# Small attentions of a hybrid layer stack: requests, maxima and stores in another order, and TensorE products without a use in four places

## The diff under test

The list `order` is rebuilt: a turn follows two pieces after the last piece of its round, wherever that falls, rather than at fixed places behind the value products; 0.8 of the first pair's columns come before the first scores, and pieces may run up to 1.95 pairs ahead. SyncE issues the stacking of the second and third pair before the first maxima are moved, and always one pair earlier than before. It moves the maxima of pair + 3 before it stores a pair, and stores both halves of a pair in one go (the last pair apart). Products without a use ("keep_busy", 128 by 320 columns each) are added behind the projections (70, 45 and 105 of them), behind each wide piece of the first rounds (2), and around a spread at the end (12 and 6).

```diff
-PIECES_AHEAD = 1.8
+PIECES_AHEAD, TURN_BEHIND = 1.95, 2
+BUSY_UNTIL_STACK = {"mha": 70, "mqa": 45, "mla": 105}
+BUSY_AT_PIECE = 2
...
# small_projections, mla, end of the TensorE program
+                pe.wait_ge(swapped.sem, swapped.at(2))
+                keep_busy(k, BUSY_UNTIL_STACK[kind])
...
# small_projections, mha and mqa, end of the TensorE program
+                if kind == "mha":
+                    pe.wait_ge(by_act.sem, by_act.at(2))
+                keep_busy(k, BUSY_UNTIL_STACK[kind])
...
# small_attention_stage
-    order, n = [], 0
+    order, n, open_rounds = [], 0, []
...
     def emit_pieces(up_to):
         nonlocal n
-        made = []
         while n < len(pieces) and lead[n] < up_to:
             order.append(("piece", n))
-            made += [("turn", ends[n])] if n in ends else []
+            if n in ends:
+                open_rounds.append((n, ends[n]))
             n += 1
-        return made
-
-    first_round = lead[min(ends) + 1]
-    late = emit_pieces(first_round)
-    emit_pieces(lead[min(ends) + 1 + ring])
-    order += late
-    emit_pieces(first_round + 0.75 * (per_turn - first_round))
+            if open_rounds and n > open_rounds[0][0] + TURN_BEHIND:
+                order.append(("turn", open_rounds.pop(0)[1]))
+        if n == len(pieces) and open_rounds and lead[n] < up_to:
+            order.append(("turn", open_rounds.pop(0)[1]))
+
+    emit_pieces(0.8 * per_turn)
+    cold_pieces = n
     order += [("scores", (g, u)) for g in range(ahead) for u in range(2)]
-    late = emit_pieces(per_turn)
+    emit_pieces(per_turn)
...
-               N - ahead: [("inverse", 1), ("spread", (1, 1)), ("project", (2, (0, 1))), ("inverse", 2), ("project", (3, (0, 1))),
+               N - ahead: [("inverse", 1), ("spread", (1, 1)), ("inverse", 2), ("project", (2, (0, 1))), ("project", (3, (0, 1))),
...
     for g in range(0, N, ahead):
-        soon = []
         for a in range(2 * ahead):
             if g + ahead + a // 2 < N:
                 order.append(("scores", (g + ahead + a // 2, a % 2)))
-            if g == 0 and a == 3:
-                order += late
-                late = []
-            soon += emit_pieces(quota(g, 0.3 + 0.7 * (a + 1) / (2 * ahead)))
+            emit_pieces(quota(g, 0.3 + 0.7 * (a + 1) / (2 * ahead)))
         order.append(("values", (g, g + 1)))
-        order += late + soon + outputs.get(g, [])
-        late = emit_pieces(quota(g + ahead, 0.3))
+        order += outputs.get(g, [])
+        emit_pieces(quota(g + ahead, 0.3))
...
                     piece(m)
+                    if m < cold_pieces and pieces[m][4] > BANK // 2:
+                        keep_busy(k, BUSY_AT_PIECE, bank=0)
...
+                    if m == (1, 1):
+                        keep_busy(k, 12, bank=0)
                     spread_inverse(*m)
+                    if m == (1, 1):
+                        keep_busy(k, 6, bank=0)
...
# copy_half on ScalarE
-                act.wait_ge(stored[c].sem, stored[c].at(pair * 64))
+                act.wait_ge(stored[pair % 2].sem, stored[pair % 2].at(64 * (pair // 2)))
...
# end of a round on VectorE, before the row maxima of both blocks are joined in mx
                 if m in ends:
                     _, first, stop = rounds[ends[m]]
+                    dve.wait_ge(turned.sem, turned.at(ends[m]))
...
# SyncE
-            def store(pair, c):
+            def store(pair, c=None):
...
             stack(1)
+            stack(2)
             for r in range(2):
                 move_maxima(r)
-            stack(2)
+            stack(3)
...
-            store(0, 0)
             move_maxima(2)
-            stack(3)
+            stack(4)
             for pair in range(pairs - 2):
-                if pair:
-                    store(pair, 1)
                 move_maxima(pair + 3)
-                stack(pair + 4)
-                store(pair, 0 if pair else 1)
-            store(pairs - 2, 1)
-            store(pairs - 2, 0)
+                store(pair)
+                stack(pair + 5)
+            store(pairs - 2)
             store(pairs - 1, 1)
             sp.wait_ge(inv.sem, inv.at(2))
             store(pairs - 1, 0)
```

More of the change, by code:

```diff
@@ L740, in small_attention_stage @@
                 order.append(("scores", (g + ahead + a // 2, a % 2)))
-            if g == 0 and a == 3:
-                order += late
-                late = []
-            soon += emit_pieces(quota(g, 0.3 + 0.7 * (a + 1) / (2 * ahead)))
+            emit_pieces(quota(g, 0.3 + 0.7 * (a + 1) / (2 * ahead)))
         order.append(("values", (g, g + 1)))
-        order += late + soon + outputs.get(g, [])
-        late = emit_pieces(quota(g + ahead, 0.3))
-    assert n == len(pieces) and not late
+        order += outputs.get(g, [])
+        emit_pieces(quota(g + ahead, 0.3))
+    assert n == len(pieces) and not open_rounds
     use, uses = 0, {}
@@ L943, in inverse_of @@
                 first, stop = ((0, HALF), (HALF, P), (HALF, P))[event]
-                dve.wait_ge(stored[1].sem, stored[1].at(64 * (pairs // 2, pairs, pairs)[event]))
-                dve.wait_ge(stored[0].sem, stored[0].at(64 * (pairs // 2, pairs - 1, pairs)[event]))
+                dve.wait_ge(stored[0].sem, stored[0].at(64 * (pairs // 4, pairs // 2, pairs // 2)[event]))
+                dve.wait_ge(stored[1].sem, stored[1].at(64 * (pairs // 4, pairs // 2, pairs // 2 + 1)[event]))
                 if event == 2:
@@ L1009, in move_maxima @@
                                 .then_inc(moved.sem, 16)
-            def store(pair, c):
-                sp.wait_ge(copied.sem, copied.at(nth_copy[pair, c] + 1))
-                cols = slice(c * BANK, (c + 1) * BANK)
+            def store(pair, c=None):
+                halves = slice(0, 2) if c is None else slice(c, c + 1)
+                sp.wait_ge(copied.sem, copied.at(max(nth_copy[pair, half] for half in range(halves.start, halves.stop)) + 1))
                 for u in range(2):
@@ L1016, in store @@
                     at = h % (H // C) * HD
-                    sp.dma_start(ot[at:at + HD, h // (H // C), cols], ob[row:row + HD, c, :]).then_inc(stored[c].sem, 16)
-                    sp.dma_start(sums[h * NT + 4 * c:h * NT + 4 * c + 4, :], ob[row + HD:row + HD + 1, c, :].rearrange("a (r t) -> a r t", t=P))\
-                        .then_inc(stored[c].sem, 16)
+                    cols = slice(halves.start * BANK, halves.stop * BANK)
+                    sp.dma_start(ot[at:at + HD, h // (H // C), cols], ob[row:row + HD, halves, :].rearrange("p c t -> p (c t)"))\
+                        .then_inc(stored[pair % 2].sem, 16)
+                    sp.dma_start(sums[h * NT + 4 * halves.start:h * NT + 4 * halves.stop, :],
+                                 ob[row + HD:row + HD + 1, halves, :].rearrange("a c (r t) -> a (c r) t", t=P)).then_inc(stored[pair % 2].sem, 16)
             def stack(pair):
@@ L1064, in small_attention_stage @@
         copied.base += 2 * pairs
-        for c in range(2):
-            stored[c].base += 64 * pairs
+        stored[0].base += 64 * (pairs // 2)
+        stored[1].base += 64 * (pairs // 2 + 1)
 def small_attention(k, kind):
```

## The program it belongs to

```python
def _L0_attn_a_ref(x, Wq, bq, Wk, bk, Wv, bv, Wo, bo):        # mha
    q = jnp.einsum('btc,hcd->bhtd', x, Wq) + bq[None, :, None, :]
    k = jnp.einsum('btc,hcd->bhtd', x, Wk) + bk[None, :, None, :]
    v = jnp.einsum('btc,hcd->bhtd', x, Wv) + bv[None, :, None, :]
    scores = jnp.einsum('bhtd,bhsd->bhts', q, k) * scale
    probs = jax.nn.softmax(scores + causal, axis=-1)
    y = jnp.einsum('bhts,bhsd->bhtd', probs, v)
    return y.transpose(0, 2, 1, 3).reshape(Bn, Tn, H * D) @ Wo + bo

x = x + mha(layernorm(x))
x = x + moe(layernorm(x))
x = x + shifted_attention(layernorm(x))
x = x + moe(layernorm(x))
x = x + mqa(layernorm(x))
x = x + mla_block(x)
x = x + differential_attention(layernorm(x))
x = x + mla_block(x)
```

## Baseline

| what | value |
|---|---|
| time, median of 3 (lowest to highest) | 2804.91 us (2800.39 to 2815.7) |
| time of the profiled execution | 2803.46 us |
| span in its trace | 2801.7 us |
| PE busy | 2473.4 us (88%) |
| DVE busy | 1552.2 us (55%) |
| ACT busy | 1038.6 us (37%) |
| POOL busy | 702.0 us (25%) |
| mean granted TensorE clock | 0.932 |

### Its profile

How to read it: one execution, slowest core, us unless ns; L and a number is a source line. 1 busy time by engine, 2 the same in 40 slices (tenths; PEclk the granted TensorE clock), 3 DMA queues, 4 the chain that set the end, 5 groups by cost and what they waited for, 6 DMA issues and landing times. The chain is left out here.

```text
span 2801.7 us, 36019 instructions
## 1 busy us (share of the span) xinstructions
PE 2473.4 (88%) x11974; PEld 1521.5 (54%) x11974; DVE 1552.2 (55%) x4128; ACT 1038.6 (37%) x2022; POOL 702.0 (25%) x902
## 2 busy tenths in 40 slices
PE   6897899979899998899958867989999999968989
PEld 3234677634788885777622332255566666732255
DVE  6767233366577678233467647845535363547844
ACT  2463122223444443122214622631455363623621
POOL 2123577600000003477611230200112121230200
PEclk8898999989999999999968986999999999986989
DMA  4331355520000001355621021101100000021101
GB/s 141 116 132 53 105 159 167 180 64 30 16 12 13 16 11 47 106 160 161 183 76 40 18 79 53 45 23 43 33 8 18 8 18 8 1 79 52 45 23 43
DMA packets 100196, 180.83 MB, mean 65 GB/s; under 512 B 28384, under 2 KB 53488, under 8 KB 99386
## 3 DMA queue, kind: packets, MB, share of 16 engines
q1 hardware_dynamic: 76914, 119.62, 14.3%
q0 software_dynamic: 18432, 44.11, 5.4%
q10 hardware_dynamic: 4680, 14.94, 1.4%
HBM read 133.76 MB, written 52.53 MB: 66 GB/s over the span
## 5 line engine op out<-in xcount | busy, mean ns | idle before, releaser
L898 ACT ACTIVATE e<-ps 128x1024 f32<-128x1024 f32 (+3 forms) x384 | 296.3, 810 | 330.4 <-PE ps L815 329.5
L795 PE MATMUL ps<-ks,qs 96*128 96x512 bf16 (+3 forms) x768 | 256.7, 381 | 100.5 <-DMA ks<-scratch_k_parts 61.7
L916 DVE CUSTOM_DVE_ANT_0 ps<-ps,mask 128x128 f32<-128x128 f32 (+3 forms) x512 | 243.8, 505 | 65.2 <-PE ps L795 65.1
L782 POOL TENSOR_SCALAR_AFFINE_SELECT e<-e 128x256 f32<-128x256 f32 x256 | 106.2, 419 | 569.0 <-ACT e L898 568.3
L1469 PE MATMUL ps<-expert_w_in,xt 128*128 128x352 f32 x768 | 239.7, 462 | 0.0
L815 PE MATMUL ps<-qs,ks 99*128 99x512 bf16 (+3 forms) x768 | 212.9, 342 | 22.2 <-DMA qs<-neg 16.2
L1430 POOL DMA_INDIRECT scratch_expert_out<-y,to_row x192 | 200.9, 1047 | 89.6 <-issue 54.5
L795 PEld LDWEIGHTS ps<-ks,qs 96*128 96x128 bf16 x768 | 71.6, 101 | 277.0 <-DVE raw L916 92.4
L1118 POOL DMA_INDIRECT rows<-scratch_expert_in,from_row x192 | 186.8, 973 | 95.3 <-issue 43.3
L834 PE MATMUL ps<-e,v 128*17 128x512 f32 (+3 forms) x1536 | 189.8, 511 | 3.1 <-issue 1.3
L918 DVE TENSOR_REDUCE raw<-ps 128x1 f32<-128x512 f32 x256 | 175.8, 687 | 20.5 <-PE ps L795 17.2
(11 more groups left out here) (290 smaller groups left out, 4623.1 us busy)
## 6 DMA issues: line engine op xcount, KB each, us to landing
expert_w_in<-in_expert_w_in SPq DMA_DIRECT2D x64, 352.0 KB, 3.7
scratch_expert_out<-zero ACTq DMA_DIRECT2D x24, 512.0 KB, 3.8
expert_w_out<-in_expert_w_out SPq DMA_DIRECT2D x64, 176.0 KB
choices<-scratch_expert_out SPq DMA_DIRECT2D x10, 1024.0 KB, 6.4
qs<-scratch_q_parts SPq DMA_DIRECT2D x152, 64.0 KB, 2.2
scratch_q_parts<-q SPq DMA_DIRECT2D x18, 256.0 KB
ks<-scratch_k_parts SPq DMA_DIRECT2D x24, 192.0 KB, 3.0
w<-in_diff_w SPq DMA_DIRECT2D x4, 1027.0 KB, 4.8
```

The lines of the kernel that those rows point to most:

```text
L795: nc.tensor.matmul(ps[:, at:at + w], qs[0:ROWS, h * T + i * P:h * T + (i + 1) * P], keys, start=True, stop=True).then_inc(ready.sem, 1)
L898: nc.scalar.activation(e[:, g % e_ring, :, 0:w], k.ps[:, bank:bank + 2, 0:w], ACT.Exp).then_inc(e_ready.sem, 1)
L916: nc.vector.tensor_tensor_reduce(bank, bank, mask[:, BANK - w:BANK], 1.0, -3.0e38, ALU.add, ALU.max, best).then_inc(freed.sem, 1)
```

## Expected

VectorE was taken to bound the first 21.6 us, then two DMA waits and products at a clock of about 0.63. 8.5 us in each of three attentions (about 25) plus 6 in mqa made 31 us: 2774 us, range 2745 to 2803.

## On the chip

The kernel now needs 1.4% less time.

The changed kernel takes 2764.66 us (median of 4 runs, 2762.37 to 2770.11) against 2806.26 us before: ratio 0.9856, 95% interval 0.9841 to 0.9872, about 40 us faster.

A forecast was written before the change was run, and what follows sets the result against it.

The forecast's parts named there:

- two DMA waits, 8 us in each of three attentions, go because SyncE stacks earlier and moves before it stores: Start of mha and both mla attentions: waits of 4.28 us (third pair's stack) and 3.76 us (moved maxima) vanish, 8.0 us.
- the third pair's stack, now ahead of the first maxima, delays the first scores by 6.5 us: Before the first scores: stack waits for the second's landing (2.5 us), then issues for 4.1 us; scores about 6.5 us later.
- a filled prologue keeps the clock up and saves 6 us of TensorE's work in each start: After the first stretch: TensorE's 8.22 and 9.03 us at clocks 0.64 and 0.62 need about 11 us at full clock.
- turns and a warmer end give 1 us in each attention: Turns placed behind their rounds, together with a warmer clock at the attention's end, may give 1 us.
- mqa gains 6 us: The mqa attention: a stack is only three DMAs, so nothing is delayed; gain put at 6 us.

## Looking back

### Why the prediction was right, and where its steps were wrong

The forecast was 2774 us, faster by 31 us; the kernel takes 2764.66 us, faster by 40 us. Direction and range held, in part by luck: the gain did not come from where it was placed, the largest cause was put at a part of 1 us for each attention, and terms that were too large made up for it.

**Main cause.** The new list of work is what makes the kernel faster. With the list alone in the kernel before (SyncE's program old, no products without a use) it took 2775.07 us against 2803.46, ratio 0.9899 (0.988 to 0.9919), about 28 of the 40 us. With the products added to it, SyncE's program still old, it was 0.9861, as much as the full change (0.9856). The new requests of SyncE were not tried without the new list, so what they would give alone is open. The turns in the list (TensorE's transposes of a round's row maxima, which VectorE then negates and SyncE moves under the queries) now stand two pieces behind the end of their rounds. Two effects are seen:

- The second round's turn came 17 pieces behind its round, and SyncE's queue stood still for it with the third pair's stack behind. With the turn 2 pieces behind, the moves of the maxima were over 8 us earlier (70.82 against 78.81 us, both with SyncE's old program and the products without a use) and the wait for the third pair's keys was gone. Moving this one turn gave about 6 us (ratio 0.9978, 0.9963 to 0.9992).
- Later turns stood right behind the value products and with no piece between round and turn; a round of the second mla took 15.41 us, with the new list 14.78 us. TensorE's wait ahead of the turn stayed (0.57 us, then 0.64 us); its wait of 0.41 us behind it, for VectorE's negation, went. In the profiled executions of the list alone and of the kernel before, the last seven eighths of the value products (each attention's 49th to last of 384) took 9.9 us less in all four attentions together.

These two make about 16 of the 28 us. The remainder is not separated, and neither is what moved the 9.9 us: the list also lets pieces run 1.95 instead of 1.8 pairs ahead, which was not tried alone. The runs with one turn moved scatter from 2784.93 to 2806.79 us, and the fastest of them, the one with a trace, would leave no remainder.

**Step: two DMA waits, 8 us in each of three attentions, go because SyncE stacks earlier and moves before it stores.** They went, but the cause was half wrong. With SyncE's old program and the rest changed, the time was 2767.56 us (ratio 0.9861), equal to the full change, and the wait for keys (4.28 us before) stayed away; with nothing but the second round's turn moved it went too. So the late turn held the stack up, and moving the turn is enough to free it; whether moving the stack alone would have been enough as well was not run. Only the 3.76 us for moved maxima came back, as 3.55 us, and these hung on SyncE's order of moves and stores. The trace before had shown the late turn: of SyncE's twelve small moves six were issued in 3.77 us, and the other six only after the turn at 73.35 us:

```profile
57.17 3.77 SPq L1008 DMA_DIRECT2D qs<-neg  x6
...
74.61 3.65 SPq L1008 DMA_DIRECT2D qs<-neg  x6
```

```profile
73.35 0.37 PE L803 MATMUL ps<-ident,mx 128*8 128x128 f32 x1
```

The Trainium skill, "DMA: Bandwidth & Descriptors", section "Anatomy of one DMA — SWDGE (gpsimd) path", says of DMA engines that they do not wait on semaphores and that any such wait happens on the issuing sequencer before dispatch. The trace agrees for SyncE's queue: the stack behind those moves was issued at 78.30 us, 0.04 us after the last of them.

**Step: the third pair's stack, now ahead of the first maxima, delays the first scores by 6.5 us.** This was right in kind and close in size: TensorE waited 7.33, 5.10 and 3.58 us in the three attentions that stack keys, and the first value products came 8.8, 6.7 and 4.9 us later there, 0.3 us in mqa. In the first of them the stack was issued 2.70 us after the last request of the one before it and took 5.65 us to issue, against 2.5 and 4.1 us in the forecast. The wait cost its full length. With the first move put ahead of that stack the kernel took 2746.47 us, ratio 0.9778 against 0.9856. SyncE's new program as a whole was a draw for this reason: against the changed kernel with SyncE's old program, 19 us were lost before the first value products and 19 us won behind them.

**Step: a filled prologue keeps the clock up and saves 6 us of TensorE's work in each start.** This failed. In the first attention the clock did enter the pieces at 1.00, but VectorE set their pace, so the first value came no earlier: without any reordering, the products alone left it at 25.0 against 24.8 us after the first piece in mha. And the clock did not last. With the products alone it was 0.63 from 72 to 84 us and 0.51 from 84 to 98 us, no better than the 0.64 and 0.62 before; in the changed kernel it was at 0.50 from 72 to 84 us, behind the new wait. Taking all products out left the stretch from the first to the last value product as it was (127.2 against 126.8 us in mha, 121.5 against 121.3 in the second mla). The Trainium skill, "TensorE: Matmul & The Clock Gate", section "HAM oscillation — how this bites in real kernels", describes how a wait for a DMA throttles the clock so that the work behind it starts cold. The trace agrees: behind the wait of 7.33 us, four products of the scores took 1.68 us, and 0.92 us where no such wait stood before them.

**Step: turns and a warmer end give 1 us in each attention.** This term was far too small. The ends alone gained 1.6, 3.0, 1.5 and 3.0 us, which is where the products without a use pay: sixteen projections took 3.69 us with them and 5.95 us without. All of them together are worth 5 to 7 us in the changed kernel (2771.93 us and ratio 0.9873 without them, 2764.66 us and 0.9856 with them; the intervals overlap) and 16 us in the kernel before (ratio 0.9944). The turns, put at a part of this 1 us, belong to the list that gave 28 us.

**Step: mqa gains 6 us.** This was too small by half: it gained 13.4 us from its first piece to its last projection, the most of the four, since it lost next to nothing at the first scores, as forecast, and won 10.7 us between its first and last value product.

### What to carry to other kernels

Where an in-order DMA queue shows a group of small transfers that took many times their issue time, look for the producer that it waits for, and move that producer up in its engine's list, before rearranging the queue. A hand-off between engines wants a place that follows the round that it ends, and not a fixed one in the list, and other work behind it until the answer is there; a fraction of a microsecond in each round repeats as often as the loop does. Before a large transfer goes ahead of small ones in a queue, ask who waits for the small ones: here one stack in front of the first maxima cost 16 us of waits before the first scores of three attentions. Fill TensorE's waits where its own work follows, as at an end; ahead of a stretch that another engine paces it wins little.

### What was not expected of the hardware

In mqa the clock fell with no long wait at all. After its first scores TensorE had no idle time over 0.65 us and was busy 12.30 of 15.00 us, but the granted clock of that stretch of the changed kernel was 0.63; just before, with products without a use between the pieces, it had been 1.00 at a busy time of 8.55 of 11.40 us:

```profile
1446.60:1458.00 11.40, 8.55 (x48) 3.83 (x49) 11.12 (x42) 0.83 (x1) 0.00 (x0) 1.00 0.29 71
1458.00:1473.00 15.00, 12.30 (x40) 3.50 (x40) 13.47 (x48) 2.71 (x4) 1.62 (x4) 0.63 0.21 54
```

The fall came at about 1462 us, behind 2 us in which TensorE was busy for 1.06 us:

```profile
1460.00:1462.00 2.00, 1.06 (x5) 0.30 (x5) 1.90 (x9) 0.42 (x1) 0.61 (x2) 1.00 0.00 0
1462.00:1464.00 2.00, 1.34 (x3) 0.31 (x3) 1.90 (x7) 0.00 (x0) 0.00 (x0) 0.51 0.02 5
```

Four score products took 1.68 us at half clock and 0.92 us at the full one, so the second stretch holds less work than its busy time seems to say. The fall cost nothing that shows: VectorE was busy 13.47 of the 15.00 us.
